# Moving the low-part subtractions of the feed-forward weight chunks from GpSimd to VectorE in a decoder-layer kernel

**Profiler page.** The page is one execution under the profiler, slowest core; times in us unless marked ns, Lnnn a source line. Parts: engine busy times, 40 slices in busy tenths (PEclk is TensorE's granted clock), DMA queues, the critical chain, the costliest instruction groups (busy, mean ns, idle before and its releaser), DMA issues.

```text
span 256.6 us, 3948 instructions; the slowest of 8 cores (250.3 to 256.6 us)
## 1 busy us (share of the span) xinstructions
PE 230.9 (90%) x1312; PEld 157.2 (61%) x1312; DVE 165.6 (65%) x544; ACT 119.8 (47%) x198; POOL 114.6 (45%) x92
## 2 busy tenths in 40 slices
PE   7578889997899888899999999979898998999992
PEld 6475576535568345557644345524586898888881
DVE  6596974876559978794799899053398414270225
ACT  2442516560624401483576577569933543532400
POOL 5113499449870330118950104548375533163302
PEclk9979999999999999999999999999999999999998
DMA  5690868975540997495189290262252263031004
GB/s 135 214 263 22 194 177 180 248 174 160 126 102 15 159 118 140 95 177 68 47 183 145 54 148 10 88 163 85 82 157 92 81 150 97 0 110 56 0 3 164
DMA packets 25956, 30.03 MB, mean 117 GB/s; under 512 B 3272, under 2 KB 15304, under 8 KB 25928
## 3 DMA queue, kind: packets, MB, share of 16 engines
q1 hardware_dynamic: 25936, 29.78, 50.8%
HBM read 23.71 MB, written 5.87 MB: 115 GB/s over the span
## 4 chain that ended last, share of the span: by engine, by line
PE 56%; DVE 18%; DMA 8%; issue 7%; ACT 5%; POOL 4%; SPq 1%; ACTq 0%; DVEq 0%; POOLq 0%
PE proj L931 10%; PE down L1130 10%; PE up L1114 10%; PE max L1028 5%; PE score L1056 5%; DVE max L826 4%; PE score L1059 4%; PE heads_ps L1081 4%; DMA probs<-in_self_wq 3%; POOL cross_k_blocks L587 3%; PE sums_ps L1081 3%; DMA cross_q_stack<-cross_shift_rows 3%; DMA cross_shift_rows<-cross_shift_t 3%; DVE cross_row_max L826 2%; DVE self_row_max L820 2%
## 5 line engine op out<-in xcount | busy, mean ns | idle before, releaser
L826 DVE CUSTOM_DVE_ANT_0 max<-max,mask_q 128x256 f32<-128x256 f32 x128 | 50.3, 452 | 4.4 <-issue 4.3
L667 ACT ACTIVATE probs<-score,padc_f 128x512 f32<-128x512 f32 x56 | 36.9, 688 | 19.2 <-PE score L1059 18.5
L899 DVE CAST hid<-h 128x256 fp32r<-128x256 f16 (+1 forms) x28 | 17.7, 650 | 29.7 <-ACT h L694 21.2
L1114 PE MATMUL up<-xf,w0r 128*128 128x256 f32 (+1 forms) x224 | 33.6, 299 | 1.8 <-ACT h L694 1.8
L1114 PEld LDWEIGHTS up<-xf,w0r 128*128 128x128 f32 x224 | 30.9, 189 | 5.4 <-issue 2.2
L1028 PE MATMUL max<-cross_k_blocks,q 128*128 128x512 f32 x64 | 30.0, 493 | 3.5 <-DVE cross_row_max L826 3.0
L1130 PE MATMUL down<-w1r,hid 128*128 128x512 f32 x128 | 32.2, 392 | 0.0
L557 POOL TENSOR_TENSOR w0r<-stage,w0r 128x1024 fp32r<-128x1024 f32 x8 | 19.8, 2481 | 26.4 <-ACT w0r L608 24.7
L557 POOL TENSOR_TENSOR w1r<-stage,w1r 128x1024 fp32r<-128x1024 f32 x8 | 19.3, 2419 | 23.1 <-ACT w1r L608 23.1
L1056 PE MATMUL score<-cross_q_stack,cross_k_stack 97*128 97x512 f32 x56 | 25.1, 471 | 2.8 <-DMA cross_q_stack<-cross_shift_rows 2.8
L694 ACT ACTIVATE h<-up,bias 128x256 f16<-128x256 f32 (+1 forms) x28 | 13.9, 503 | 28.0 <-PE up L1114 23.6
(11 more groups left out here) (142 smaller groups left out, 374.8 us busy)
## 6 DMA issues: line engine op xcount, KB each, us to landing
stage<-in_w SPq DMA_DIRECT2D x16, 512.0 KB, 4.1
self_q_stack<-self_q_rows SPq DMA_DIRECT2D x12, 256.0 KB, 4.6
cross_q_stack<-cross_q_rows SPq DMA_DIRECT2D x12, 256.0 KB, 8.9
self_q_rows<-q SPq DMA_DIRECT2D x8, 256.0 KB, 3.7
cross_q_rows<-q SPq DMA_DIRECT2D x8, 256.0 KB, 3.1
x_keep<-in_x SPq DMA_DIRECT2D x4, 256.0 KB, 6.1
probs<-in_self_wq SPq DMA_DIRECT2D x2, 512.0 KB, 8.6
stage<-in_ctx_t SPq DMA_DIRECT2D x2, 512.0 KB, 6.9
```

Of the source, the lines that this page charges most:

```text
L667: act.activation(probs[:, place, u % 4, :], score_bank(A, m, u)[1][:, :], ACT.Exp, bias=pad, scale=A.scale).then_inc(A.exp_done, 1)
L826: mx = dve.tensor_tensor_reduce(one, one, mask_q[m][:, qt, :], 1.0, -FLOOR, ALU.add, ALU.max, A.row_max[:, qt, blk + j, c:c + 1])
L1114: mm = pe.matmul(up_ps[n % 2][:, t0 * P:t1 * P], w0r[f // 4 % 3][h][:, k, f % 4 * P:(f % 4 + 1) * P], xf[:, k, t0 * P:t1 * P], start=(k == ...
```

**Timings so far.**

- time, median of 3 runs (lowest to highest): 259.62 us (257.0 to 273.18)
- profiled execution: its time, span of the slowest core: 258.79 us, 256.6 us
- spans of the 8 cores: 250.3 to 256.6 us
- busy: PE / DVE / ACT / POOL: 230.9 / 165.6 / 119.8 / 114.6 us
- chain that ended last: PE, DVE, DMA, issue: 56%, 18%, 8%, 7%

**Computes.**

```python
x = x + attn(layernorm(x))               # causal, 16 heads of 32, one shared key/value head
x = x + xattn(layernorm(x), ctx, masks)  # 32 heads of 16, 8 key/value groups, two masks
X = layernorm(x).reshape(-1, 512).astype(float16)
D = gelu(X @ W0.T + bias0).astype(float16)        # W0: 2048 x 512
x = x + (D @ W1.T + bias1).astype(float16)        # W1: 512 x 2048
```

**Change tried.**

`split_low` of chunks 12 to 27 runs on VectorE. VectorE's list gets these sixteen steps between its own, each in the place that the diff shows; GpSimd's list loses them. Chunks 3 to 11 stay on GpSimd and chunks 0 to 2 on VectorE. The steps for chunks 12 to 27 count on a semaphore of their own, on which the loads and TensorE wait.

```diff
 POOL_ORDER:
-bias_residual C1.1, head_low C0.0, hold_for_spread S1, split_low 12, head_low C0.1, split_low 13-15, ffn_root 0.0.1, split_low 16-20,
-ffn_root 1.0, ffn_root 1.1, split_low 21-27
+bias_residual C1.1, head_low C0.0, hold_for_spread S1, head_low C0.1, ffn_root 0.0.1, 
+ffn_root 1.0, ffn_root 1.1
 VECTOR_ORDER:
-max_scan C1.17, normalise C0.0, max_scan C1.18-28, invert C0.1, max_scan C1.29-30, normalise C0.1, max_scan C1.31, shifts C1.1,
-add_residual C0.0-1, ffn_stats 0.0.1, invert C1.0, ffn_norm 0.0.1, normalise C1.0, head_low C1.0, hidden 0, invert C1.1, hidden 1-2,
-add_residual C1.0, normalise C1.1, head_low C1.1, ffn_stats 1.0, hidden 3-5, add_residual C1.1, ffn_stats 1.1, ffn_norm 1.0, ffn_norm 1.1,
-hidden 6-27
+max_scan C1.17, normalise C0.0, max_scan C1.18-28, invert C0.1, max_scan C1.29-30, normalise C0.1, max_scan C1.31, shifts C1.1, split_low 12-13,
+add_residual C0.0, split_low 14, add_residual C0.1, ffn_stats 0.0.1, split_low 15, invert C1.0, ffn_norm 0.0.1, normalise C1.0, split_low 16, head_low C1.0, hidden 0, split_low 17, invert C1.1, hidden 1, split_low 18, hidden 2,
+add_residual C1.0, normalise C1.1, head_low C1.1, ffn_stats 1.0, hidden 3-4, split_low 19, hidden 5, split_low 20, add_residual C1.1, ffn_stats 1.1, ffn_norm 1.0, ffn_norm 1.1,
+hidden 6, split_low 21, hidden 7, split_low 22, hidden 8-10, split_low 23, hidden 11-18, split_low 24-25, hidden 19-21, split_low 26, hidden 22-25, split_low 27, hidden 26-27
 def chunk_done(n):
+            if n >= FFN_CHUNK:
+                return split_lo_ffn, n + 1 - FFN_CHUNK
             return (split_lo_dve, n + 1) if n < FIRST else (split_lo_pool, n + 1 - FIRST)
 VectorE's split_low(n):
-                dve.tensor_tensor(low, staged(n), high.bitcast(F32), ALU.subtract).then_inc(split_lo_dve, 1)
+                dve.tensor_tensor(low, staged(n), high.bitcast(F32), ALU.subtract).then_inc(split_lo_dve if n < FIRST else split_lo_ffn, 1)
```

More of the change, by code:

```diff
@@ L310, in build @@
         first_in, chunk_in = [sem(f"first_in{n}") for n in range(3)], [sem(f"chunk_in{n}") for n in range(2)]
-        split_hi, split_lo_dve, split_lo_pool = sem("split_hi"), sem("split_lo_dve"), sem("split_lo_pool")
+        split_hi, split_lo_dve, split_lo_pool, split_lo_ffn = sem("split_hi"), sem("split_lo_dve"), sem("split_lo_pool"), sem("split_lo_ffn")
         ident_set, masks_set, consts_set, stacks_set = sem("ident_set"), sem("masks_set"), sem("consts_set"), sem("stacks_set")
```

**Outcome.** Faster: a run takes 0.5% less time than it did.

| | before | after |
|---|---|---|
| time, median of 18 runs (lowest to highest) | 257.18 us (256.23 to 273.18) | 256.14 us (254.55 to 258.66) |
| ratio of the times, 95% interval | | 0.995 [0.9926, 0.9974] |
| span of the slowest core in the profile | 256.6 us | 253.6 us |
| busy on that core: PE / DVE / ACT / POOL | 230.9 / 165.6 / 119.8 / 114.6 us | 231.4 / 170.9 / 119.4 / 75.7 us |

By the ratio the kernel became faster by 0.5%, 1.3 us.

The account below looks back on a forecast made before the run. TensorE was taken to bound the last 100 us, with 4.5 us of waits to win back. Terms -1.1 - 0.5 + 1.0, rounded to about -1 us with smaller collisions gone, gave 258.5 us, range 255.8 to 261.3.

Parts of the forecast that it names:

- TensorE sets the end: Last 100 us: TensorE idles only 4.5 us, so moving work between other engines gives back at most that, through its waits.
- The collision of GpSimd's subtraction with a pair of VectorE multiplications: Before the second head projection: the pair no longer stalls beside a GpSimd split, TensorE's wait goes, saving 1.1 us.
- The late subtraction of chunk 19: Split 19 ends near 197 us, not 192.7; chunk 21 loads later, hidden 7 stands behind split 21: about 1 us lost.
- The spill of the shift rows: TensorE's wait behind the DMA of the cross shift rows stays, perhaps 0.5 us shorter.
- The 0.7 us of the gelu behind the load of chunk 23: Chunk 23's load still waits for split 21, ending near 205 us as before; TensorE's 0.7 us wait for the gelu stays.
- the new wait and the old one: New: about 1 us for hidden 7. Old: 0.7 us for the gelu behind chunk 23's load, said to stay.
- The level: The whole kernel's forecast time: 258.5 us, range 255.8 to 261.3.
- Its three terms: -1.1 us for the second head projection's wait, -0.5 for the shift-row spill, +1.0 for the new hidden 7 wait.
- smaller collisions: Other GpSimd and VectorE collisions, said to go; no separate size, used in rounding the sum to about -1 us.
- The strongest way to slower: Chunk 21's load takes 5.9 us from release to use, hidden 7 comes 2 to 3 us late, time 262 us.

**Why the prediction was right in its main mechanism and wrong in its level and in two terms.**

The main cause of the measured 0.5% is that two waits of TensorE went and a third came. The wait behind the stalled VectorE went on all eight cores (1.3 us between the two head projections, 8.80 to 7.50). The wait for the shift rows went on the cores that had it (21.11 to 20.67 us in the median, 22.36 to at most 20.68 where it was longest). Against that, the stretch behind the second head projection grew by 0.8 us in the median and by up to 2.3 us. By these medians the third took back 0.8 of the first one's 1.3 us. With the subtractions of the first two feed-forward chunks alone on VectorE, which shortens the wait for the shift rows, the kernel took 255.65 us against 256.69 (0.9942; on four of its eight cores a late load also let the stalled pair go free), while with all the others there and these two left on GpSimd it took 256.81 (0.9992). The intervals of these two ratios, 0.9897 to 0.9988 and 0.9943 to 1.0041, overlap, so the share of each in the time is not settled; the stretches in the traces are.

- **TensorE sets the end, and only its waits can give time back.** Right. What moved was its waits: 38.9 us less work on GpSimd became 1.3 us. But the list of waits was read on the slowest core alone. A wait for the shift rows that the view names as a DMA wait stood on that core only, and a second gelu wait on two of the eight.
- **The collision of GpSimd's subtraction with a pair of VectorE multiplications ends, 1.1 us are saved.** Right. The pair of multiplications fell from 2.95 to 0.75 us and the head projection came 1.3 us sooner on most cores. Delaying GpSimd's subtraction in the old kernel, with no work moved, gave the same 7.5 us between the head projections, and one GpSimd subtraction that nobody waits for, added to the changed kernel, made it 9.25 us. Neither moved the whole kernel's time clear of noise (both 0.998 of the kernel before, with intervals that hold 1), since other waits grew or shrank in exchange. Of such a pair the Trainium skill (SBUF — State Buffer, sections "Who interferes with whom" and "Summary: rules for kernel authors") says that a VectorE instruction with two SBUF inputs contends with a GpSimd instruction that reads SBUF, and that the second to issue blocks until the first is finished. The traces agree: in the kernel with only the first two subtractions moved, a pair that began at 185.13 met a GpSimd subtraction that began at 185.20 and took 2.95 us, while on another core the pair began at 185.43, the subtraction at 186.22, and the pair took 0.75 us; a transpose that reads PSUM took 0.67 us in the old kernel, from 186.68 us on, beside a GpSimd subtraction that ran from 186.63 to 189.03, and 0.68 us in the changed one with GpSimd idle.
- **The late subtraction of chunk 19 makes `hidden 7` late (VectorE's cast that TensorE's `down 7` needs), about 1 us lost.** Right in mechanism: the only new wait of the slowest core was 0.87 us behind hidden 7. The stretch grew by 0.77 us in the median and by 2.3 us on one core. But only four cores waited for `hidden 7`; four, two of them the same, waited 0.4 to 0.9 us before the transpose of normalised tokens, behind the load and the subtraction of chunk 20, and that wait was not foreseen. With the subtraction of chunk 19 moved ahead of three other steps, both waits were gone, the stretch was back at 10.46 us on six cores, and the kernel took 254.09 us, ratio 0.9885 from four runs. That place in the list is not the only way to the loss: with only the first two subtractions moved, the same stretch was 10.8 to 12.5 us on the four cores where the load of chunk 19 came late.
- **The spill of the shift rows, perhaps 0.5 us shorter.** Right in the median, too small where it counts. The spill itself fell from 3.6 to 1.8 us and the stretch by 0.44 us in the median, but it went from 22.36 to 20.65 us, 1.7 us, between the slowest core before and the slowest after, and the slowest core sets the time.
- **The 0.7 us of the gelu behind the load of chunk 23 stay.** Wrong. Two cores had that wait before (50.87 and 50.85 us from the last transpose to the end), and none after (at most 50.11). Counted from the second head projection on the slowest cores, the subtraction that lets this load start ended about as late as forecast (10.3 us behind it, before 9.9). But ScalarE took the chunk 5.0 us later and did not wait for it, where it had waited and taken it 5.9 us later before, and TensorE, held up in the stretch before, was itself 1.1 us later there (last transpose 11.6 us behind the projection, before 10.5). The forecast held the new wait and the old one for independent. That the first hid the second fits these figures; no run separates it from the faster load, and six of the eight cores had no such wait before either.
- **The level.** This is the step that failed most. The forecast of 258.5 us was the 259.62 us of three runs less 1.1 us. The median of 18 runs was 257.18 us before and 256.14 after, inside the range of 255.8 to 261.3, but the forecast itself lies 1.3 us above the kernel before: against it, 258.5 us means slower, and the kernel became faster. The starting point was 2.4 us too high: three runs from 257.0 to 273.18 us do not fix a median to the 1 us that was to be forecast. The difference was nearly right, in part by luck. Its three terms, -1.1, -0.5 and +1.0, add up to -0.6 us; the rest up to 1.1 was put down to smaller collisions, for which no row gave a price, and the stretches show nothing for them: 20.67 us up to the first of the two head projections, against 20.49 with only the first two subtractions moved, and 49.95 against 49.86 us behind the last transpose. The strongest way to slower (262 us through a load of 5.9 us) did not come; the load of chunk 21 took 5.1 us on the slowest core, from its issue at 194.77 to its use at 199.91, for a loss of 0.9 us there.

**What to carry to other kernels.**

When work moves off one engine, price first what the old engine stalled in others while it worked: VectorE gained sixteen subtractions of 1.23 us and was busy only 3.6 us longer in the median of the cores. Read the waits on each core, not on the slowest alone. Then follow each moved step as the one that frees a buffer: where it stands in an in-order list sets when the next load starts, and a step that waits for a load is best without anything behind it that the bottleneck needs soon. Of the two, the earlier release did more here: it brought the stretch back on six cores, the reordering behind late loads on four. A small transfer on the critical path is sensitive to how long ahead of it a large one was issued, so the step that releases the large one matters even on an idle engine.

**What the runs showed of the hardware.**

- Beside a GpSimd subtraction some VectorE instructions stall until it ends, and are not merely slowed: two multiplications that take 0.75 us took 2.95 to 3.00 us beside one of 2.4 to 2.6 us. A cast with a single input stalls too: a `hidden` of 128x256 takes 0.29 us, and in the kernel before one that began at 212.43, beside a subtraction from 212.11 to 214.50, took 2.22 us. The two transposes out of PSUM did not stall (0.67 us). The profile counts the stall as busy time, so VectorE's busy share before overstated its work.
- The stalls depend on arrival. In one and the same kernel (the first two chunks' subtractions on VectorE, the rest on GpSimd) four cores stalled and four did not, because a load landed later (by 0.7 us against the pair on the core shown); the head projections were 8.8 or 7.5 us apart, with nothing in between.
- A 16 KB spill issued 1.5 us behind a 512 KB load took 2.8 to 4.7 us until the read back was issued, over three kernels with that order; issued 2.25 us behind it, 1.5 to 2.4 us. A gap 0.7 us wider saved 1.8 us in the median of the changed kernel, 3.6 to 1.8. On one SDMA engine, says the Trainium skill (DMA: Bandwidth & Descriptors, section on queues, rings and completion order), descriptors of a row are consumed in ring order; that the spill's descriptors stood behind those of the load would agree with these times, but no run here shows the rings.
